# A convolution and feed-forward stage, rebuilt from whole steps into slots

## The diff under test

The order of work in the first stage is no longer written as steps. Each period of a batch is cut into 48 slots, and a table for each engine says in which slot, counted from the batch's own start, each job is issued; jobs of up to four batches meet in one sweep. PSUM is split by use: four banks (`ps_c`) for the transforms, four (`ps_f`) for turning, projecting and the feed-forward part, handed out by tables. The joined spectra go into `quarters_in`, those for the inverse transform into the second half of `prod`. Two residues share a bank in the inverse transform, the last third of the projection and the down projection, so one instruction evicts both. The normalising moves from VectorE to ScalarE, with a small new instruction that prepares its bias. The second stage keeps its work and gets other numbers in its slot tables and some other banks.

```diff
+SLOTS = 48
+PE1_AT = dict(turn0=-27, proj=(-22, -18, -18, -15, -12, -10), dft0=(-3, -3, -3, -1), idft0=(19, 20), dft1=(23, 23, 23, 25),
+              idft1=(40, 42), turn1=49, gate=(52, 56, 56, 58, 59, 66), up=(53, 54, 60, 62, 65, 66), down=(77, 81))
+ACT1_AT = dict(apply0=-32, turned0=-27, odd=(-3, 23), apply1=50, turned1=52, silu=(53, 55, 56, 59, 61, 63))
+POOL1_AT = dict(scale0=-28, combine=(7, 36), residual=(39, 39, 42, 47), scale1=53)
+DVE1_AT = dict(moment=(-36, 47), shift=(-31, 50), split=(-22, 54), proj=(-18, -14, -13, -5, -4, -1), fold=(5, 27), spec0=(6, 10),
+               spec1=(29, 32), out=(16, 38), gate0=(23, 25), gate1=(46, 47), hidden=(57, 58, 61, 62, 67, 68), residual4=(83, 96))
-             z=(11, 20, 27, 36), out=(38, 38, 39, 41), turn1=47, gate=(48, 50, 55, 55, 57, 57), up=(57, 59, 59, 61, 62, 62),
-             down=(63, 63, 63, 65))
+             z=(10, 20, 27, 36), out=(38, 38, 38, 41), turn1=47, gate=(48, 50, 55, 55, 56, 56), up=(57, 59, 59, 61, 62, 62),
+             down=(63, 63, 63, 67))
...
-            quarters = sb("quarters", [P, RES, 2 * D], F32, work)
+            quarters_in = sb("quarters_in", [P, RES, 2 * D], F32, work)
...
-            ps_all = [work.enter_context(nc.psum_tensor(f"ps{p}", [P, 4, 512], F32)) for p in range(2)]
-            ps = [[ps_all[p][:, n, :] for n in range(4)] for p in range(2)]
+            ps_c = [bank(f"pc{n}", work) for n in range(4)]
+            ps_f = [bank(f"pf{n}", work) for n in range(4)]
...
+                def sweep(b, p, half, live):
+                    for u in range(SLOTS):
+                        if 2 in live:
+                            part(b - 2, p, half - 1, u + 2 * SLOTS)
+                        if 1 in live:
+                            part(b - 1, 1 - p, half if p else half - 1, u + SLOTS)
+                        if 0 in live:
+                            part(b, p, half, u)
+                        if -1 in live:
+                            part(b + 1, 1 - p, half + 1 if p else half, u - SLOTS)
...
+            turn_bank = ((2, 3), (0, 1))
+            proj_bank = (0, 2, 3, 1, 2, 3)
+            gate_bank = (2, 1, 2, 3, 0, 0)
+            up_bank = (3, 0, 1, 2, 3, 1)
+            down_bank = (1, 0)
+            dft_bank = ((0, 1, 2, 3), (2, 3, 0, 1))
+            idft_bank = ((0, 1), (2, 3))
...
+                def idft(b, s, q):
...
+                    pe.wait_ge(spec_ready, b * 4 + s * 2 + q + 1)
+                    for h in range(2):
+                        r = 2 * q + h
                         for cs in range(2):
-                            mm = nc.tensor.matmul(ps[p][r][:, cs * D:(cs + 1) * D], dft_fwd[:, r, cs, :], proj[p][:, r, 0:D], start=True, stop=True)
-                        mm.then_inc(dft_done[p], 1)
...
+                            mm = nc.tensor.matmul(ps_c[idft_bank[s][q]][:, h * D:(h + 1) * D], dft_inv[:, r, cs, :],
+                                                  prod[:, cs, r, D:], start=(cs == 0), stop=(cs == 1))
+                    mm.then_inc(idft_done, 1)
...
+                def ln_apply(b, x, p, w):
+                    act.wait_ge(ln_shifted[w], b + 1)
...
+                    for t in range(TT):
+                        nc.scalar.activation(x_norm[:, t, :], x[:, t, :], ACT.Identity, scale=moments[p][:, w, t, 2:3],
+                                             bias=shift[p][:, w, t, :]).then_inc(ln_normed[w], 1)
...
-                def ln_apply(i, p, w):
-                    src = (x_in, x_res)[w][p]
-                    dve.wait_ge(ln_rstd[p], i * 2 + w + 1)
-                    for t in range(TT):
-                        nc.vector.tensor_scalar(x_norm[:, t, :], src[:, t, :], moments[p][:, w, t, 0:1], moments[p][:, w, t, 2:3],
-                                                ALU.subtract, ALU.mult).then_inc(ln_normed[p], 1)
...
+                def ln_shift(b, p, w):
+                    dve.wait_ge(ln_rstd[w], b + 1)
+                    nc.vector.scalar_tensor_tensor(shift[p][:, w], moments[p][:, w, :, 0:1], -1.0, moments[p][:, w, :, 2:3],
+                                                   ALU.mult, ALU.mult).then_inc(ln_shifted[w], 1)
...
+                    for h, op in enumerate((ALU.add, ALU.subtract)):
+                        nc.vector.tensor_tensor(prod[:, :, 2 * h:2 * h + 2, D:].rearrange("p c q n -> p q c n"),
+                                                fold[:, 0].rearrange("p a (c n) -> p a c n", c=2),
+                                                fold[:, 1].rearrange("p a (c n) -> p a c n", c=2), op).then_inc(spec_ready, 1)
...
+                def gate_x(b, p, s, q):
...
+                    nc.vector.tensor_tensor(proj[p][:, 2 * q:2 * q + 2, 0:D], ps_c[idft_bank[s][q]][:].rearrange("p (t n) -> p t n", t=2),
+                                            proj[p][:, 2 * q:2 * q + 2, (s + 1) * D:(s + 2) * D], ALU.mult).then_inc(gate_put, 1)
...
+                def ffn_residual(b, p, q):
+                    dve.wait_ge(down_done, b * 2 + q + 1)
+                    nc.vector.tensor_tensor(x_res[p][:, 2 * q:2 * q + 2, :], ps_f[down_bank[q]][:].rearrange("p (t n) -> p t n", t=2),
+                                            x_res[p][:, 2 * q:2 * q + 2, :], ALU.add).then_inc(x2_ready, 1)
```

More of the change, by code:

```diff
@@ L364, in build @@
[L364 to L379, removed]
+            shift = two("shift", [P, 2, TT, 1])
@@ new lines, in build, with at, pipeline @@
+            x1_ready, gate_done, silu_done, up_done, hid_ready = (sem("x1_ready"), sem("gate_done"), sem("silu_done"),
+                                                                  sem("up_done"), sem("hid_ready"))
+            down_done, x2_ready = sem("down_done"), sem("x2_ready")
+            def at(b, n):
+                return isinstance(b, int) and b == n
+            def pipeline(eng, part):
+                def sweep(b, p, half, live):
[8 more added lines that the diff above has]
+                            part(b + 1, 1 - p, half + 1 if p else half, u - SLOTS)
+                sweep(-1, 1, -1, (-1,))
+                sweep(0, 0, 0, (0, -1))
+                sweep(1, 1, 0, (1, 0, -1))
+                with eng.Fori(0, (B - 4) // 2) as i:
+                    for p in range(2):
+                        sweep(i * 2 + (2 + p), p, i + 1, (2, 1, 0, -1))
+                sweep(B - 2, 0, B // 2 - 1, (2, 1, 0, -1))
+                sweep(B - 1, 1, B // 2 - 1, (2, 1, 0))
+                sweep(B, 0, B // 2, (2, 1))
+                sweep(B + 1, 1, B // 2, (2,))
@@ L388, in _, with part @@
             def _(sp):
[L389 to L406, removed]
+                src = a["L0_attn_a_x"].rearrange("b (q r) d -> b q r d", r=RES)
+                dst = x_mid.rearrange("b (q r) d -> b q r d", r=RES)
+                def part(b, p, half, s):
+                    if s == SP1_AT["load"]:
+                        if not at(b, 0) and not at(b, 1):
+                            sp.wait_ge(x1_ready, (b - 1) * TT)
+                        sp.dma_start(x_in[p][:], src[b]).then_inc(x_loaded[p], 16)
+                    if s == SP1_AT["store"]:
+                        sp.wait_ge(x2_ready, b * 2 + 2)
+                        sp.dma_start(dst[b], x_res[p][:]).then_inc(x_stored[p], 16)
+                pipeline(sp, part)
                 all_stored(sp)
@@ L410, in _, with turn @@
             def _(pe):
[L411 to L416, removed]
-                    for k in range(KD):
+                def turn(b, w):
+                    for k in range(KD):
+                        if w == 0:
+                            if k == 0:
+                                if at(b, 0):
+                                    pass
+                                elif at(b, 1):
+                                    pe.wait_ge(proj_put, 5)
+                                else:
+                                    pe.wait_ge(hid_ready, b * KH - 8)
+                            elif k == 1:
+                                if at(b, 0):
+                                    pass
+                                elif at(b, 1):
+                                    pe.wait_ge(proj_put, 6)
+                                else:
+                                    pe.wait_ge(hid_ready, b * KH - 7)
+                        else:
+                            if k == 0:
+                                if at(b, 0):
+                                    pe.wait_ge(proj_put, 7)
+                                else:
+                                    pe.wait_ge(x2_ready, b * 2)
+                            elif k == 1:
+                                if at(b, 15):
+                                    pe.wait_ge(x2_ready, 29)
+                                else:
+                                    pe.wait_ge(proj_put, b * 6 + 10)
@@ L418, in turn @@
                         for t in range(TT):
                             if k == 0:
[L420 to L430, removed]
+                                pe.wait_ge(ln_normed[w], b * TT + t + 1)
```

(226 more changed lines are left out.)

377 lines of the change are left out of this document (154 added, 223 removed).

## The program it belongs to

```python
def long_conv(x, proj_w, proj_b, filter_time):            # order = 2, fft_size = 1024
    p = (jnp.einsum('bld,de->ble', x, proj_w) + proj_b).reshape(B, L, order + 1, D)
    v = p[:, :, 0, :]
    for stage in range(order):
        vf = jnp.fft.rfft(v, n=fft_size, axis=1)
        ff = jnp.fft.rfft(filter_time[stage], n=fft_size, axis=1)
        conv = jnp.fft.irfft(vf * ff, n=fft_size, axis=1)[:, :L, :]
        v = conv * p[:, :, stage + 1, :]
    return v

def ffn(x, wg, wu, wd):                                    # hidden size 768
    gate, up = jnp.einsum('bsd,hd->bsh', x, wg), jnp.einsum('bsd,hd->bsh', x, wu)
    return jnp.einsum('bsh,dh->bsd', jax.nn.silu(gate) * up, wd)

x = x + long_conv(layernorm(x), ...)     # first stage
x = x + ffn(layernorm(x), ...)           # first stage
x = x + selective_scan(layernorm(x), ...)   # second stage
x = x + ffn(layernorm(x), ...)              # second stage
```

## The kernel as it stood

| what | us |
|---|---|
| median of three runs | 3194.62 (3192.87 to 3195.44) |
| the profiled execution, its own time | 3194.9 |
| its span in the profile | 3193.1 |
| TensorE busy | 2756.6 (86%) |
| VectorE busy | 2497.3 (78%) |
| GpSimd busy | 1844.0 (58%) |
| ScalarE busy | 1487.9 (47%) |

### Its profile

The page is one execution under the profiler, slowest core; times in us unless marked ns, Lnnn a source line. Parts: engine busy times, 40 slices in busy tenths (PEclk is TensorE's granted clock), DMA queues, the critical chain, the costliest instruction groups (busy, mean ns, idle before and its releaser), DMA issues. The chain is left out here.

```text
span 3193.1 us, 38106 instructions
## 1 busy us (share of the span) xinstructions
PE 2756.6 (86%) x13124; PEld 2077.0 (65%) x13124; DVE 2497.3 (78%) x2874; ACT 1487.9 (47%) x2293; POOL 1844.0 (58%) x968
## 2 busy tenths in 40 slices
PE   3688888888888877799998899899899999989978
PEld 3577777667767635566766666666666667666666
DVE  4887887888788518987888978878878878878892
ACT  3011111111111136576676675775775776766752
POOL 0333233334333218777867777777777777777790
PEclk7799999999999888899999999999999999999999
DMA  3000000000000010110210210101101102101100
GB/s 118 7 14 20 20 13 13 20 20 13 13 20 13 7 65 28 60 54 21 74 54 21 74 54 21 73 37 38 60 18 71 54 20 74 54 20 67 54 14 14
DMA packets 58216, 120.04 MB, mean 38 GB/s; under 512 B 8001, under 2 KB 35650, under 8 KB 58050
## 3 DMA queue, kind: packets, MB, share of 16 engines
q1 hardware_dynamic: 54336, 117.88, 10.4%
q10 hardware_dynamic: 3714, 0.05, 0.1%
HBM read 100.62 MB, written 17.30 MB: 37 GB/s over the span
## 5 line engine op out<-in xcount | busy, mean ns | idle before, releaser
L1341 POOL TENSOR_TENSOR drive<-b_all,du 128x1024 f32<-128x1024 f32 x512 | 1224.1, 2407 | 341.6 <-DVE state L1388 338.1
L1388 DVE TENSOR_TENSOR_SCAN state<-pd,drive 128x1024 f32<-128x1024 f32 x512 | 1150.8, 2275 | 208.8 <-issue 137.0
L1210 ACT ACTIVATE pd<-delta,a_neg 128x511 f32<-128x511 f32 x1024 | 662.2, 682 | 255.3 <-DVE state L1388 254.2
L887 PE MATMUL py<-ident,state 128*128 128x128 f32 x4096 | 528.5, 279 | 106.9 <-DVE state L1388 101.0
L887 PEld LDWEIGHTS py<-ident,state 128*128 128x128 f32 x4096 | 472.5, 144 | 218.8 <-DVE state L1388 130.0
L569 POOL TENSOR_TENSOR prod<-prod 128x512 f32<-128x512 f32 x128 | 256.2, 2031 | 440.9 <-DVE prod L642 440.9
L1049 PE MATMUL pm<-xh,w_dt 128*128 128x512 f32 x512 | 241.1, 616 | 36.5 <-ACT xh L1243 36.5
L1019 PE MATMUL pm<-m_hidden,tap_diag 128*128 128x512 f32 x512 | 227.8, 592 | 0.8 <-ACT xh L1238 0.8
L527 ACT ACTIVATE gated<-ps 128x512 f32<-128x512 f32 x96 | 57.5, 599 | 319.7 <-PE ps L471 273.3
L533 ACT COPY quarters<-ps 128x512 f32<-128x512 f32 x64 | 37.5, 586 | 347.7 <-PE ps L447 347.7
L1162 PE MATMUL pm<-wd,m_hidden 128*128 128x256 f32 x768 | 175.1, 385 | 26.1 <-DVE x_back L1436 25.0
(11 more groups left out here) (168 smaller groups left out, 4905.1 us busy)
## 6 DMA issues: line engine op xcount, KB each, us to landing
b_all<-b_mid SPq DMA_DIRECT2D x128, 512.0 KB, 6.2
x_in<-in_L_attn_a_x SPq DMA_DIRECT2D x16, 512.0 KB, 3.3
x_mid<-x_res SPq DMA_DIRECT2D x16, 512.0 KB, 2.6
x_front<-x_mid SPq DMA_DIRECT2D x16, 512.0 KB, 3.9
x_back<-x_mid SPq DMA_DIRECT2D x16, 512.0 KB, 4.8
out_x<-x_back SPq DMA_DIRECT2D x16, 512.0 KB, 2.9
filt<-in_L_attn_a_filter_time SPq DMA_DIRECT2D x1, 1024.0 KB, 12.5
w_in<-in_L_attn_b_W_in SPq DMA_DIRECT2D x1, 1024.0 KB, 14.2
```

The source lines that it names most:

```text
L887: mm = nc.tensor.matmul(ps_y[:, t * P:(t + 1) * P], state[u % STATES][:, j, t * P:(t + 1) * P], ident[:], start=(g == 0 and j == 0 and t = ...
L1210: e = nc.scalar.activation(decay[u % 2][:, j, 1:], delta[:, k, 1:], ACT.Exp, scale=a_neg[:, k, n:n + 1])
L1341: nc.gpsimd.tensor_tensor(drive[u % DRIVES][:], b_all[:, g * GN:(g + 1) * GN, :], du[:, k, :].unsqueeze(1).to_broadcast([P, GN, L]), ALU.m ...
L1388: nc.vector.tensor_tensor_scan(state[u % STATES][:].rearrange("p g n -> p (g n)"), decay[u % 2][:].rearrange("p g n -> p (g n)"), drive[u ...
```

## Expected

The first stage was taken as bound by no single engine, TensorE and VectorE waiting in turn; 16 batches, each 6.5 us shorter, give 105 us, all else unchanged: 3194.6 - 105 = 3090 us, range 3055 to 3140 us.

## Measured

Run time went down by 4.2%.

The changed kernel takes 3061.16 us (median of four runs, 3060.14 to 3065.22) against 3195.03 us before: a ratio of 0.9584, 95% interval 0.9567 to 0.96. That is 134 us less.

What follows compares the result with a forecast made beforehand.

Steps and rivals of the forecast that it cites:

- VectorE's smaller work: First stage: normalising to ScalarE takes 2.8 us a batch off VectorE, merged evictions 0.7, new shift adds 0.3; about 49 needed.
- The convolution chain as a bound: First stage: transforms, combines, products and joins 44 us a batch, folds, copies and gates some 13; with overlap about 53 stays.
- A period of 56.5 us, 6.5 less: First stage: in-order issue reaches none of the bounds, so a batch takes 56.5 us; 16 batches give 105 us.
- Filling and draining: First stage's start and end: as long as before, since a batch's own chain hardly shortens.
- The second stage, counted as nothing: Second stage: other slots but the same work, so no change, with 15 us of uncertainty.
- The way to a slower kernel: First stage: new fixed order and cross-batch bank waits hold TensorE up more; 65 us a batch, 3226 us; slower: 0.08.

## Looking back

### Why the prediction was right in total, and wrong in its parts

**Forecast 3090 us, measured 3061 us.** The time lies within the forecast range of 3055 to 3140 us. Part of that is luck, as two errors of opposite sign went into the sum: the first stage was forecast at -105 us and gave -85, the second at 0 and gave -50.

**The main cause of the measured outcome: TensorE's hand-overs in the first stage,** that is, its waits for the results of other engines. The first stage gave 85 of the 134 us. TensorE works through about 54 to 56 us a batch in either kernel. In the old one it also waited 8.3 us a batch, in the new one 4.0, and it was busy 54.1 instead of 55.8 us for the same matmuls, at a granted clock of 0.97 instead of 0.95. The 4.3 and 1.7 us are the 6.0 us that a batch got shorter. The new issue order and the split of PSUM by use (with the pairs in one bank) do this without the other savings: with normalising back on VectorE, one tile for both spectra and single evictions, the kernel took 3057.24 us, as good as the 3061.16 us of the whole change. Slots and PSUM split were not taken apart from each other. The other 50 us came from the second stage's tables and banks, below.

**VectorE's smaller work.** The prediction took VectorE from 51.8 to about 49 us a batch, as one of the bounds that fall. The work was sized well: 49.1 us against 52.1, of which the merged evictions, estimated at 0.7 us, gave 0.5. That it would pay was not so. With all of it put back in the new order, VectorE was busy 52.1 us and the time stayed, so there the saving lies off the path. (ScalarE, taken as idle four fifths of the time, was idle even more: it was busy 16.90 of 140 us.) In the old order, moving the normalising to ScalarE made the kernel 63 us slower (3259.47 us), but VectorE's busy time fell by only 0.5 us a batch, as its spectrum products took 1760 ns instead of 1484, so what less work is worth there stays open.

**The convolution chain as a bound.** The prediction expected that separate tiles for the spectra in and out, with other banks, let the next batch's first transform overlap this one's end, so that about 53 us of chain stay a batch. The separate tile isn't needed: with one tile the copy of the next spectra has only to wait for inverse transforms that TensorE issues before the next transform anyhow, and the period stayed at 58.0 us. Whether the chain bounds the period was not measured by itself.

**A period of 56.5 us, 6.5 less.** That the engines wait for each other in turn, and that a new order with other banks shortens this, was right, and the size nearly: 58.08 us, 5.98 less than 64.06. The prediction had read the old period from one batch (63.05 us); over twelve it is 64.06 us. Sixteen times 5.98 is 95.7 us.

**Filling and draining, forecast to be as long as before.** Mis-sized: the first stage less 16 periods takes 62.9 us and took 52.1, so 10.8 us come back. A batch's jobs now lie in 132 slots, of which 48 are a period, which may be why; it wasn't tried.

**The second stage, counted as nothing for other slots with the same work, give or take 15 us.** This is the step that failed. Its slot tables and banks alone, put into the old kernel, gave 52 us: 3143.05 against 3195.36 us. Same work doesn't mean same time: in the second stage, with the old slots, VectorE's softplus remainder (one elementwise instruction of the scan's step size) took 1.80 us where it took 1.13 us with the new ones, and VectorE waited 6.3 us a batch for the output projection. Neither half pays much by itself. With the tables of ScalarE, GpSimd and VectorE alone VectorE's 2.8 us a batch came free and the kernel took 3188.7 us; with TensorE's table and banks alone it took 3222.65 us. The rows for this were within reach before the result: the same group of instructions had a mean of 1801 ns for 128x512 elements, where an instruction of that shape with an operand in PSUM took 0.7 us.

**The way to a slower kernel** (TensorE held up more by a new fixed order, 65 us a batch) did not come in the changed kernel, but a new place in a fixed order can cost that much: the old kernel with only TensorE's second-stage table and banks exchanged was 0.9% slower, and the one with only the normalising moved to ScalarE 2%.

### What to carry to other kernels

Where engines issue in a fixed order and none is busy all the time, read the busiest engine's waits by releaser and move the work so that each wait is covered; relieving another engine that has idle time can do nothing (3057.24 us with all local savings undone, 3061.16 with them), and a job moved to an idle engine can still hold up what comes behind it there (3259.47 us with the normalising at the end of ScalarE's step). Judge a schedule as a whole: slot tables and banks that saved 52 us together saved 7 us in one half and cost 27 us in the other. And don't count new slot numbers with the same work as zero: look for instructions whose mean is far above that of the same shape elsewhere, as a sign that the slots matter; here their shortening alone brought 7 us.

### What the runs showed of the hardware

**A VectorE instruction with both inputs in SBUF stood until GpSimd's running instruction was through.** Timeline of the second stage of the kernel before:

```profile
2006.67 7.03 POOL L1341 TENSOR_TENSOR drive<-b_all,du 128x1024 f32<-128x1024 f32 x3 [4.59 <-DVE state L1388]
...
2010.87 0.72 DVE L1422 SCALAR_TENSOR_TENSOR xh<-xh,d_skip,pm 128x512 f32<-128x512 f32 x1
...
2011.51 2.74 DVE L1413 SCALAR_TENSOR_TENSOR onep<-onep,expo 128x512 f32<-128x512 f32 x1
```

The instruction on `xh`, with one input in PSUM, takes 0.72 us in the middle of GpSimd's work. The next one, of the same shape with both inputs in SBUF, takes 2.74 us and ends at 2014.25, 0.55 us after GpSimd's third instruction (2013.70). Over this whole kernel the 64 instructions of the first kind took 0.71 to 0.75 us, the 64 of the second 0.69 to 2.80 us. The 512 instructions of the scan, whose first input is in PSUM, took 2.26 to 2.29 us each. The Trainium skill, "SBUF — State Buffer", section "Who interferes with whom", says that VectorE and GpSimd share one pair of SBUF ports, which is an exclusive lock; that a VectorE instruction with two SBUF inputs contends there with a GpSimd instruction that reads SBUF; and that one with at most one SBUF input, outside the 2-port modes, does not. This trace agrees, with 2.74 and 0.72 us.

**TensorE's granted clock fell behind some short waits.** In the changed kernel TensorE idles 2.06 us, does transposes singly with gaps of 0.16 us, and idles 0.73 us more. Its granted clock is then 0.52, the 1.2 GHz level, and back at 1.00 (2.4 GHz) a little later; the matmul pairs take 1.06 us and then 0.62.

```profile
654.91 0.33 PE L465 MATMUL pf<-ident,x_norm 128*128 128x128 f32 x1 [2.06 <-ACT x_norm L682]
...
657.88 1.17 PE L589 MATMUL pf<-x_t_hi,wg_hi 128*128 128x512 f32 x2 [0.73 <-ACT x_t_hi L688]
```

```profile
657.88:661.40 3.52, 3.52 (x9) 2.79 (x9) 3.52 (x5) 0.53 (x1) 0.00 (x0) 0.52 0.07 28
661.50:668.00 6.50, 6.50 (x30) 5.35 (x29) 4.35 (x6) 1.22 (x3) 3.61 (x3) 1.00 0.00 0
```

The waits alone don't say when it falls. In the changed kernel with normalising back on VectorE, waits of 1.86 and 0.68 us around eight transposes were followed by a clock of 0.53 (599 to 602 us), and in the next batch waits of 1.71, 0.73 and 0.95 us by one of 1.00 (657 to 663 us). In the kernel with all local savings of the first stage undone the clock over twelve periods was 0.99 instead of 0.97, and TensorE was busy 53.3 us a batch instead of 54.1, beside waits of 4.8 instead of 4.0 us. In the old order with normalising on ScalarE two falls came in one batch (0.50 from 685.95 to 692 us, 0.52 from 699 to 702 us), and the clock from 400 to 960 us was 0.92 against 0.95 in the kernel before. The Trainium skill, "TensorE: Matmul & The Clock Gate", section "What's actually happening", gives the clock two states, 1.2 GHz and 2.4 GHz; the rows agree with these two levels (0.52 and 1.00).
